# Local attention of a fused six-stage kernel: another order of the same steps, with two weight splits of the first job placed behind its first projections

## The edit

The same steps with the same operands stand in the plan, and no buffer, wait or operation is added or taken away. What is new is their order: most ticks of `TABLE` and `LOADS` move by 0.1 to 2 ticks, the largest being `load_part` of the first key half (16.83 to 12.55), `load_back` of W1 and W2 (75.9 to 70.47, 78.58 to 75.89), the last job's `roll` (61.35 to 59.21), `fs` (59.12 to 57.24) and `f_scale` (66.66 to 67.67, with `ft` right behind it at 68.06). In the first job, the two splits of the key weights move from before and between the first query steps to behind both query projections and their sums of squares.

```diff
-    TICKS, HEADS, FEATURES, LOW, ROLL = 24, 24.18, 16.45, 17.33, 61.35
-    FIRST = (-4.49, -2.0, 6.78, 9.17)
+    TICKS, HEADS, FEATURES, LOW, ROLL = 24, 24.18, 16.68, 17.81, 59.21
+    FIRST = (1.66, 3.01, 7.33, 8.71)
...
-             (68.64, "load_back", 3, (0,)), (75.9, "load_back", 3, (1,)), (78.58, "load_back", 3, (2,)))
-    TABLE = ((-5.23, "proj", 0, 0, 0), (-4.15, "proj", 0, 0, 1), (-2.06, "sumsq", 0, 0, 0),
-             (1.36, "sumsq", 0, 0, 1), (1.54, "norm", 0, 0), (3.29, "proj", 0, 1, 0), (3.58, "proj", 0, 1, 1),
+             (66.08, "load_back", 3, (0,)), (70.47, "load_back", 3, (1,)), (75.89, "load_back", 3, (2,)))
+    TABLE = ((-4.3, "proj", 0, 0, 0), (-2.76, "proj", 0, 0, 1), (-1.22, "sumsq", 0, 0, 0),
+             (-0.62, "sumsq", 0, 0, 1), (2.85, "norm", 0, 0), (3.95, "proj", 0, 1, 0),
+             (5.09, "proj", 0, 1, 1), (6.49, "sumsq", 0, 1, 0), (6.83, "sumsq", 0, 1, 1),
...
-             (56.97, "wo", 1), (59.12, "fs"), (63.39, "f_stats"), (66.66, "f_scale"), (68.52, "ft"),
-             (69.41, "w1", 0), (70, "w1", 1), (70.2, "gate", 0), (71.94, "w1", 2), (73.48, "w1", 3),
-             (73.64, "gate", 2), (74.58, "w1", 4), (75.15, "w1", 5), (75.16, "gate", 4), (78, "w2", 0),
-             (79.25, "w2", 1))
+             (40.17, "values", 0, 1), (40.61, "values", 1, 1), (56.52, "wo", 0), (56.63, "wo", 1),
+             (57.24, "fs"), (63.19, "f_stats"), (67.67, "f_scale"), (68.06, "ft"), (69.49, "w1", 0),
+             (70.05, "w1", 1), (70.28, "gate", 0), (71.87, "w1", 2), (72.77, "w1", 3), (72.78, "gate", 2),
+             (73.84, "w1", 4), (74.34, "w1", 5), (74.35, "gate", 4), (77.26, "w2", 0), (78.38, "w2", 1))
```

More of the change, by code:

```diff
@@ new lines @@
+    FIRST = (1.66, 3.01, 7.33, 8.71)
+    LOADS = ((9.29, "load_part", 3, (0, 0)), (8.78, "load_part", 3, (0, 1)), (12.55, "load_part", 3, (1, 0)),
+             (19.95, "load_part", 3, (1, 1)), (35.97, "load_part", 3, (2, 0)), (37.43, "load_part", 3, (2, 1)),
+             (8, "load_scl", 3, ()), (18.86, "tables", 3, ()), (99.51, "load_b2", 3, ()),
+             (16.65, "split", 3, (0, 0)), (15.86, "split", 3, (0, 1)), (20.73, "split", 3, (1, 0)),
+             (21.14, "split", 3, (1, 1)), (39.64, "split", 3, (2, 0)), (40.27, "split", 3, (2, 1)),
+             (66.08, "load_back", 3, (0,)), (70.47, "load_back", 3, (1,)), (75.89, "load_back", 3, (2,)))
@@ new lines @@
+    TABLE = ((-4.3, "proj", 0, 0, 0), (-2.76, "proj", 0, 0, 1), (-1.22, "sumsq", 0, 0, 0),
+             (-0.62, "sumsq", 0, 0, 1), (2.85, "norm", 0, 0), (3.95, "proj", 0, 1, 0),
+             (5.09, "proj", 0, 1, 1), (6.49, "sumsq", 0, 1, 0), (6.83, "sumsq", 0, 1, 1),
+             (7.35, "turn", 0, 0, 0), (7.44, "turn", 0, 0, 1), (7.44, "norm", 0, 1), (7.6, "proj", 1, 0, 0),
+             (7.79, "proj", 1, 0, 1), (8.02, "scale_k", 0), (9.28, "turn", 0, 1, 0),
+             (10.86, "sumsq", 1, 0, 0), (11.79, "turn", 0, 1, 1), (12.46, "sumsq", 1, 0, 1),
+             (12.84, "norm", 1, 0), (13.2, "proj", 1, 1, 0), (13.39, "turn", 1, 0, 0),
+             (14.54, "proj", 1, 1, 1), (15.34, "sumsq", 1, 1, 0), (15.95, "sumsq", 1, 1, 1),
+             (17.57, "values", 0, 0), (18.62, "turn", 1, 0, 1), (19.53, "norm", 1, 1), (21.3, "scale_k", 1),
+             (22.56, "turn", 1, 1, 0), (23.43, "turn", 1, 1, 1), (23.77, "values", 1, 0),
[4 rows of a table added]
```

## The computation

```python
def attn_layer(x, Wqkv, qs, ksc, Wo):
    q, k, v = jnp.split(x @ Wqkv, 3, -1)          # 256 -> 3 x 1024
    q, k = l2norm(q) * qs, l2norm(k) * ksc        # per head
    q = q * cos * scale + rotate_half(q) * sin * scale
    k = k * cos / scale + rotate_half(k) * sin / scale
    return local_attention(q, k, v) @ Wo          # softmax(8 q k), masked to the window
def ffn_layer(x, g, bln, W1, b1, W2, b2):
    a, gate = jnp.split((layernorm(x) * g + bln) @ W1 + b1, 2, -1)
    return a * gelu(gate) @ W2 + b2
for i in range(6):
    x = attn_layer(shift_tokens(x), ...) + x
    x = ffn_layer(shift_tokens(x), ...) + x       # shift: second half of the features comes from the token before
```

## Baseline

| | before |
|---|---|
| three runs, us | 4566.02, 4549.28, 4563.05 |
| median | 4563.05 us |
| profiled execution, time | 4564.92 us |
| profiled execution, span | 4563.1 us, mean granted clock 0.968 |
| TensorE matmuls (PE) busy | 4142.7 us, 91% |
| VectorE (DVE) busy | 3157.6 us, 69% |
| ScalarE (ACT) busy | 2855.6 us, 63% |
| GpSimd (POOL) busy | 1813.9 us, 40% |
| span of the local transformer, by its first and last steps | 1324.4 to about 3056 us |

### One profiled run, no edit

One profiled execution on the slowest core, in us unless ns is written; L12 is line 12 of the kernel. 1 busy time (PEld: TensorE's weight loads), 2 busy tenths in 40 slices (PEclk: granted clock), 3 DMA queues, 4 the chain that ended last, 5 costly groups with the idle time before them and its releaser, 6 DMA issues. The chain is left out here.

```text
span 4563.1 us, 83785 instructions
## 1 busy us (share of the span) xinstructions
PE 4142.7 (91%) x30832; PEld 2961.3 (65%) x30832; DVE 3157.6 (69%) x7409; ACT 2855.6 (63%) x5768; POOL 1813.9 (40%) x1857
## 2 busy tenths in 40 slices
PE   6899999988978999999999999977999999976898
PEld 4555555555757788787878878864555555544777
DVE  5677777776777667666676676645677877767645
ACT  3666666676866776767777776733666666653322
POOL 3222222213556555555555555513322222201544
PEclk8999999999989999999999999988999999997999
DMA  6655555535020001011010111017655555512265
GB/s 150 132 108 103 108 99 108 97 62 207 1 74 5 26 20 46 13 38 33 26 33 15 36 33 34 15 37 138 125 104 106 112 112 108 99 30 68 81 171 188
DMA packets 208206, 354.18 MB, mean 78 GB/s; under 512 B 26927, under 2 KB 110564, under 8 KB 205745
## 3 DMA queue, kind: packets, MB, share of 16 engines
q1 hardware_dynamic: 200217, 338.42, 32.8%
q0 software_dynamic: 7584, 10.39, 0.7%
HBM read 257.48 MB, written 114.98 MB: 82 GB/s over the span
## 5 line engine op out<-in xcount | busy, mean ns | idle before, releaser
L728 DVE TENSOR_REDUCE xa_m_part<-xa_ring 128x1 f32<-128x512 f32 x2048 | 1319.3, 686 | 495.2 <-PE xa_ring L879 481.0
L652 ACT ACTIVATE xa_ex<-xa_sc 128x1024 f32<-128x1024 f32 x1024 | 991.8, 1022 | 110.7 <-PE xa_sc L865 95.8
L879 PE MATMUL xa_ring<-xa_ks,xa_q_base 48*128 48x512 f32 x2048 | 519.1, 499 | 166.7 <-DVE xa_m_part L728 130.3
L1046 POOL TENSOR_SCALAR lt_p<-lt_p,lt_stat 128x192 f32<-128x192 f32 x384 | 360.4, 939 | 511.0 <-DVE lt_stat L1036 510.7
L893 PE MATMUL xa_pv<-xa_ex,xa_vs 128*17 128x256 f32 x8192 | 549.9, 386 | 1.5 <-issue 1.5
L879 PEld LDWEIGHTS xa_ring<-xa_ks,xa_q_base 48*128 48x128 f32 x2048 | 201.6, 185 | 499.9 <-DVE xa_m_part L728 429.9
L1059 ACT ACTIVATE lt_p<-lt_bank,lt_stat,lt_rq 128x128 f32<-128x128 f32 (+1 forms) x768 | 365.7, 480 | 221.4 <-DVE lt_stat L1029 216.9
L1863 PE MATMUL lt_bank<-lt_wp,lt_xt 128*128 128x512 f32 x1728 | 463.4, 410 | 14.4 <-DVE lt_xt L1706 7.7
L865 PE MATMUL xa_sc<-xa_q_base,xa_ks 50*128 50x256 f32 x4096 | 422.8, 302 | 27.7 <-ACT xa_k L624 5.2
L865 PEld LDWEIGHTS xa_sc<-xa_q_base,xa_ks 50*128 50x128 f32 x4096 | 346.5, 187 | 118.2 <-ACT xa_vs L639 24.3
L1863 PEld LDWEIGHTS lt_bank<-lt_wp,lt_xt 128*128 128x128 f32 x1728 | 315.5, 192 | 77.4 <-DVE lt_xt L1706 10.1
(11 more groups left out here) (327 smaller groups left out, 8190.7 us busy)
## 6 DMA issues: line engine op xcount, KB each, us to landing
xa_ks<-keys SPq DMA_DIRECT2D x372, 256.0 KB
keys<-xa_kp SPq DMA_DIRECT2D x128, 512.0 KB, 3.8
xa_cx<-in_ctx_t SPq DMA_DIRECT2D x64, 512.0 KB
lt_u<-in_lt_wqkv SPq DMA_DIRECT2D x54, 256.0 KB
places<-in_moe_blank SPq DMA_DIRECT2D x47, 258.0 KB, 10.0
moe_xs<-places SPq DMA_DIRECT2D x47, 258.0 KB
lt_w<-in_lt_w SPq DMA_DIRECT2D x6, 1536.0 KB
xa_q_base<-xa_m_rows SPq DMA_DIRECT2D x512, 2.0 KB
```

The source lines that it names most:

```text
L652: act.activation(x.ex[:, n % x.NE, :, :], x.sc[n % 2][:, :, :], ACT.Exp).then_inc(*x.ex_done.one())
L728: dve.tensor_reduce(x.m_part[:, i % 2, qt, h, ch:ch + 1], x.bank(n + odd), AX.X, ALU.max).then_inc(*x.dve_out.one())
L879: pe.matmul(x.bank(n + odd), x.q_base[rows, pair, b * S + qt * P:b * S + (qt + 1) * P], x.ks[unit % x.NU][rows, pair % 4, ch * 512:(ch + 1 ...
L1046: pool.tensor_scalar(sv, sv, self.stat[:, n % 5, 3, 1:2], None, ALU.mult).then_inc(*self.div_pool.one())
```

## On the chip

The kernel needs nearly the same time, 0.44% less.

The changed kernel takes 4543.31 us (median of 11 runs, 4531.82 to 4550.22) against 4563.05 us before (median of 11 runs, 4549.28 to 4573.07): a ratio of 0.9956, 95% interval 0.9945 to 0.9966, that is 20 us or 0.44% faster.

A forecast was written before the change was run, and what follows sets the result against it. The prediction took TensorE to bound the stage. From 4563 us it subtracted 4 us for the middle, 1 for the start and 1 for the end, giving 4557 us, with a range of 4540 to 4573 us.

The forecast's parts named there:

- TensorE bounds the stage: Local transformer, 1400 to 2940 us: matmuls busy 1509.94 of 1540 us and all kept; only idle time, 69 us together, can return.
- the middle: Stretch from 1400 to 2940 us with 30 us of TensorE idle time; a net gain of about 4 us was claimed.
- Faster, but by under 0.5%: Whole kernel: 4557 us against 4563 us, 0.1% less; chance of staying within 0.5% either way 0.85.
- The third: In the middle stretch, better places for the steps may remove a third of TensorE's 30 us idle, 6 to 10 us.
- the one named: Largest named wait of the middle stretch: key transposes waiting for VectorE's scaling, 14.0 us in 6 waits.
- tight pairs of steps: Feed-forward input's scaling and transpose, gates and matmuls before them: small waits put back, 24 jobs x 0.2 us = 5 us.
- At the start: First job: VectorE takes the second query projection about 1.5 us earlier, first key projection waits longer; 0 to 2 us gained.
- that price: First job: the first key projection, which waited 1.83 us for its split, waits longer by two reductions of 0.7 us.
- The end: End of the stage, 15 us of TensorE idle time: the earlier roll may give 1 us.

## Review

### Why the forecast held, and which of its steps did not

**The main cause.** The change gained 20 us (ratio 0.9956), 18.0 us of the 21.1 us between the two profiled executions in the local transformer. The largest part is TensorE's standstill ahead of the first feed-forward matmul of each job (a job is one layer of one batch, 24 in all), which the new order fills: the second query projection of a later job now runs between the transposes of the feed-forward input and those matmuls, instead of ahead of both. In two of each layer's three ordinary jobs the step from a head's last transposes to the feed-forward matmuls cost 0.9 us more than its least before and 0.06 us after, and the job fell from 68.6 to 67.8 us; in the third it cost 0.32 us before. Over jobs 6 to 23 this step fell by 10.2 us, and the jobs by 11.8 us. Giving that one projection a tick behind the transposes in the old order, and changing no other tick, brought 4534.8 us against 4563.3 us, and 22.2 us less in the stage.

Of the 18.0 us that the stage gained in the changed kernel, 5.1 us fell in the first three jobs, 11.8 us in jobs 6 to 23 and 1.8 us between, and the end lost 0.8 us. Moving the projection is sufficient, but it is not the only way to the gain: with it put back ahead of the transposes and the rest of the new order kept, the profiled stage was still 15.7 us shorter than before, while the time was 8 us shorter (4555.2 us). How much of the 20 us is this one move's in the company of the others stays open, between 2 us by the profiled stage and 13 us by the times.

**That TensorE bounds the stage, and that only its idle time can be won, held.** The stage has 9844 matmuls in both traces, and the other engines kept 400 us and more to spare in the middle.

**Faster, but by under 0.5%, held; the size was too small.** The forecast was 6 us gained, and 20 us were measured. That is 0.44%, with an interval up to 0.55%, and 3 us from the lower end of the stated range, which was as wide as it was for the spread of the runs; so the time fell inside by a narrow margin. About 3.5 us of the 21.1 us between the profiles came in stages that nobody touched. The mis-sized term is the middle: about 4 us were booked, and 11.8 us came in 18 jobs, 0.3 to 0.8 us in each ordinary one and 2.5 us in a single job with a change of layer. The sum was a third of the idle 30 us won, less 5 us put back. The third was right as a number: idle time in 1400 to 2940 us fell from 30.1 to 20.4 us. It came from another place than the one named, the 5 us did not come, and idle time was not all.

- The places were chosen by the list of waits, where the key transposes stood on top with 14.0 us. That wait did not fall but grew to 16.9 us. Most of the gain came from a wait that the same list splits up under two other names, 3.8 and 3.3 us; in an ordinary job it showed as 0.67 us.
- Idle time was taken for all that TensorE loses. In jobs 6 to 23 its idle time fell from 20.2 to 11.9 us, by 8.3 us, while the jobs got 11.8 us shorter: the other 3.5 us stood inside "busy", 2.1 us of them in the 14 ordinary jobs, where the granted clock was 1.00 in both kernels. Ahead of the wait in question, the three transposes of a head show as 0.55 us, and the next instruction starts 1.21 us after their start, of which only 0.67 us count as idle. The Trainium skill, "Perfetto Trace Analysis", section "Identifying the Most-Contended Engine", calls matmul busy time a bad measure of distance from the limit, as matmuls are pipelined; this trace agrees: the middle was 98% busy before, and 3.5 us of what the jobs gave up stood inside the busy time.

**That tight pairs of steps would put back some 5 us was wrong.** The scaling of the feed-forward input and its transposes stand closer in the new order, but TensorE does not wait for them, and the gates have 72.78, 74.35 where they had 73.64, 75.16 without a new wait (waits for the gate product fell from 5.2 to 1.2 us). What was lost lies elsewhere, at the five changes of layer: the wait for the key transposes went from 2.2 to 2.9 us. There the weight splits fill VectorE, and the second query projection's rotation now also stands between them and the transposes. With the projection put back in the new order the wait was 1.96 us; with the projection moved in the old order it was 2.03 us. So having the rotation there cost 0.9 us in the new order and nothing in the old one.

**At the start, 0 to 2 us were booked for the splits, and 5.1 us came in the first three jobs, but not from the splits.** The second query projection is taken 1.7 us earlier on VectorE, as was said. The first key projection waits 4.00 us instead of 1.83 us, but that price left out the second half of the keys, whose projection had waited another 1.70 us and waits no more: 4.00 us stand against 3.53 us. In sum nothing is won, and the second job starts at 38.2 us against 38.1 us. The new place of the splits alone, in the old order, made the stage 4.4 us longer; the old place of the splits in the new order made it 1.3 us longer. So the split move is worth about 1 us at best, and it needs the other moves. The gain came in the second and third job, where the waits for the scaled keys fell from 3.7 to 2.7 us and from 3.1 to 2.7 us. Over the first three jobs TensorE's idle time fell by 1.5 us only; the other 3.6 us are busy time of the same 622 matmuls, at a mean granted clock of 0.91 instead of 0.87 (below).

**The end** was booked at 1 us gained and lost 0.8 us.

### What to carry to other kernels

When engines walk one list in order and TensorE is 98% busy, look at each place where TensorE hands a tile to another engine and needs it back: count what it has to do meanwhile, and what that engine does first. Here one projection moved from ahead of the hand-over to behind it was worth at least as much as a whole re-ordered table (4534.8 against 4543.3 us, with intervals that just touch). Do not move it on the waiting side only: the same move on VectorE's list alone brought nothing, as the wait of about 0.9 us came back with the same size at the next use of the three banks that these steps share. And read such waits from starts of instructions in the timeline, since part of a stall is counted as busy.

### What the runs showed of the hardware

TensorE's granted clock fell behind some short waits, and by and large more often the longer the wait. At each of the five changes of layer TensorE stands once for the key transposes; the kernels differ in how long. These are the granted clocks of the 3 us behind the wait, read from stretches of the trace, for five changes of layer each. A value between 0.50 and 1.00 is the mean of a stretch in which the clock changed. "Projection moved" is the old order with the second query projection behind the feed-forward transposes, "put back" the new order with it ahead of them:

| kernel | wait, us | granted clock in the 3 us behind it |
|---|---|---|
| changed, projection put back | 1.96 | 1.00, 1.00, 1.00, 1.00, 1.00 |
| before, projection moved | 2.03 | 1.00, 0.73, 1.00, 0.69, 1.00 |
| before | 2.18 | 1.00, 0.70, 0.57, 1.00, 0.57 |
| before, new splits of the first job | 2.17 | 1.00, 0.69, 0.58, 1.00, 0.59 |
| before, moved on VectorE only | 2.83 | 0.69, 0.61, 0.53, 0.51, 0.50 |
| changed | 2.85 | 1.00, 0.50, 0.53, 0.57, 0.62 |
| changed, old splits of the first job | 2.85 | 0.72, 1.00, 0.50, 0.52, 0.57 |
| changed, key scaling earlier | 3.38 | 0.50, 1.00, 0.61, 0.50, 0.52 |

The row of one of them, in the changed kernel, with a clock of 0.50, which is the lower of the two levels, 1.2 GHz:

```profile
1823.20:1826.20 3.00, 3.00 (x13) 2.85 (x14) 1.42 (x4) 2.97 (x5) 0.98 (x1) 0.50 0.01 3
```

With the clock at 1.00, the 3 us behind the same wait held 20 matmuls; here they held 13, though TensorE shows as busy throughout. The same wait of 2.18 us was followed by 1.00 and by lower clocks in one execution. What each kernel does besides differs too, so the length of the wait is the likely reason and not one that was tested by itself. The Trainium skill, "TensorE: Matmul & The Clock Gate", section "Part 1: The HAM clock gate", says that the array runs at half rate when it was idle and is released by activity, and that with the same work the outcome varies with the moment at which it arrives; these rows agree with the first, and the mixed clocks behind equal waits fit the second.

The first jobs show it too. These are the first three jobs of the kernel before and of the changed one, with the same 622 matmuls:

```profile
1325.89:1469.32 143.43, 116.37 (x622) 90.53 (x623) 103.82 (x276) 91.28 (x227) 88.65 (x66) 0.87 0.18 61
1322.44:1460.74 138.30, 112.77 (x622) 87.33 (x623) 102.30 (x275) 91.31 (x227) 89.98 (x67) 0.91 0.19 64
```

The changed kernel took 5.1 us less there, of which 1.5 us are idle time and 3.6 us busy time. So a microsecond of wait saved can be worth more than a microsecond. In jobs 6 to 23 the clock did not decide between these two kernels: both lost 6.8 us of full-speed clock there (the distance of the granted clock from 1.00, times the length). With the projection moved alone in the old order it was 3.4 us, which is a part of what that kernel gained at the changes of layer.
